# Two spectral convolution layers: x's last channels in another order, layer 1 with its weights moving, and the coefficients loaded through two queues

### Which function is being tuned?

```python
# layer 0: group norm, 32x32 low modes, coefficients through proj
Wc = einsum('or,rijc->oijc', proj, coeff_real) + 1j * einsum('or,rijc->oijc', proj, coeff_imag)
x_ft = rfftn(gn(x), axes=(-2, -1))
out_modes = einsum('bcij,oijc->boij', x_ft[:, :, :32, :32], Wc)
x = x + irfftn(out_modes padded with zeros, s=(512, 512))
# layer 1: group norm, 12 low and 12 high rows of modes, 12 columns
x_ft = rfft2(gn(x))
lo = einsum('bixy,ioxy->boxy', x_ft[:, :, :12, :12], w1)
hi = einsum('bixy,ioxy->boxy', x_ft[:, :, -12:, :12], w2)
x = x + irfft2(lo and hi padded with zeros)
# gn: 16 groups of 2 channels, (v - mean) / sqrt(var + 1e-5)
```

### What does the change do?

It has three parts.

1. x's tail: TensorE does both halves of the last row transform before the column transform ahead of it, each of the three selections of modes (`take`) has a PSUM bank of its own, and the moments come before the last selection. VectorE takes the means after the first half of coefficient unit 0 and turns unit 1 after the spectra instead of before the means.
2. The coefficients: SyncE issues quadrants 0 and 1 of each unit, ScalarE quadrants 2 and 3 on its own queue.
3. Layer 1: the input modes are now the stationary operand and the weights the moving one, 24 matmuls of 192 columns in three PSUM tiles in place of 144 of 4 columns in one. Each tile is transposed by VectorE into SBUF and picked out by ScalarE into `o1`, and each third of `o1` is then transposed by its own matmul. The first inverse of layer 0's result is cut 3, 4 and 1 in place of 4, 2 and 2, and its work is put in another order around it.

```diff
@@ -244,6 +244,8 @@
         ym = sb("ym", 512)
         proj_in = ym[:, 0:C]
+
+        o1w = [(turn, 0), (turn, 512), (ym, 0)]
         sq_wide, dc_wide = ym[:, 0:P], ym[:, P:2 * P]
         sqs = junk_s[:, 0:NP]
         ymd = sb("ymd", 2)
@@ -265,15 +267,15 @@
         t1 = psum("t1")
         fa = [pa[:, 0:512], pa[:, 512:1024]]
         ft, zb = pb[:, 0:512], pb[:, 512:1024]
-        taken = [m0, m1]
+        taken = [m0, m1, t1]
         ymix = [pb[:, 0:512], pb[:, 512:1024], m1[:, :], pa[:, 512:1024]]
-        inv0 = [pa[:, 0:512], pb[:, 0:512]]
+        inv0 = [(0, pa, 0, 3), (3, pb, 0, 4), (7, pb, 512, 1)]
         sx = m0
         lin = t1
-        o1p = m1
-        o1t = pa
+
+        o1p = [m1[:, :], t1[:, :], pa[:, 0:512]]
         g_rows = [pb[:, 0:512], pb[:, 512:1024]]
         yb = [t0[:, :], t1[:, :], pa[:, 0:512], pa[:, 512:1024], m0[:, :], m1[:, :]]
...
@@ -422,9 +425,9 @@
                 elif slot < NS - 2:
                     sp.wait_ge(s_mix, 2 * (NR + slot - RING0 + 1))
                 elif slot < NS:
-                    sp.wait_ge(s_l1, 1)
+                    sp.wait_ge(s_l1, 3)
                 else:
-                    sp.wait_ge(s_o1t, 1)
+                    sp.wait_ge(s_o1t, 3)
                 sp.dma_start(xbuf(slot), xv[ORDER[q]]).then_inc(s_x[slot], 16)
             sp.dma_start(const[:, 0:SOON], table[:, 0:SOON]).then_inc(s_soon, 16)
@@ -439,12 +442,12 @@
             sp.wait_ge(s_sqa, 2 * used)
             sp.wait_ge(s_sqd, 2 * used)
             for u in range(HEAD):
-                load_w0(sp, u, (0, 2, 1, 3))
+                load_w0(sp, u, (0, 1))
             sp.wait_ge(s_sqd, NSQ_D)
             sp.dma_start(junk_d[:, :], col_inv).then_inc(s_ci, 16)
             for u in range(HEAD, NU):
                 sp.wait_ge(s_mix, 2 * (max(n for n in range(u) if RING[n] == RING[u]) + 1))
-                load_w0(sp, u, (0, 2, 1, 3))
+                load_w0(sp, u, (0, 1))
             sp.wait_ge(s_mix, 2 * NR)
             load_w1(sp, range(4))
             sp.wait_ge(s_lx, 1)
...
@@ -472,15 +475,16 @@
                 if half:
                     last.then_inc(s_fa, 1)
-            def last_row_transform(s):
-                pe.wait_ge(s_rows, s - 1)
-                pe.wait_ge(*loaded(2 * s))
-                for n in range(2):
-                    pe.wait_ge(*loaded(2 * s + 1, half=n))
-                    for j in (2 * n, 2 * n + 1):
-                        for i in range(2):
-                            last = row_part(s, i, j)
-                last.then_inc(s_fa, 1)
+            def last_row_transform(s, half):
+                if half == 0:
+                    pe.wait_ge(s_rows, s - 1)
+                    pe.wait_ge(*loaded(2 * s))
+                pe.wait_ge(*loaded(2 * s + 1, half=half))
+                for j in (2 * half, 2 * half + 1):
+                    for i in range(2):
+                        last = row_part(s, i, j)
+                if half:
+                    last.then_inc(s_fa, 1)
             def turn_rows(s):
                 pe.wait_ge(s_rows, s + 1)
...
@@ -617,30 +622,27 @@
                 if n == 1:
                     last.then_inc(s_tot, 1)
-            def layer1():
-                pe.wait_ge(s_w1, 4 * 16)
-                pe.wait_ge(s_prod, 2)
-                for yq in range(3):
-                    for m in range(K1):
-                        for j in range(4):
-                            kx = 4 * yq + j
-                            last = nc.tensor.matmul(o1p[32 * j:32 * j + 32, 48 * yq + 4 * m:48 * yq + 4 * m + 4],
-                                                    w1_of(0, P, [[K1 * K1, C]], K1 * m + kx),
-                                                    const[:, 48 * kx + 4 * m:48 * kx + 4 * m + 4],
-                                                    start=True, stop=True)
+            def layer1(yq):
+
+
+                for half in range(2):
+                    for j in range(4):
+                        kx, col = 4 * yq + j, 192 * half
+                        last = nc.tensor.matmul(o1p[yq][32 * j:32 * j + 32, col:col + 192],
+                                                const[:, 48 * kx + 24 * half:48 * kx + 24 * half + 32],
+                                                w1_of(0, P, [[K1, 6], [K1 * K1, C]], 6 * K1 * half + kx),
+                                                start=(half == 0), stop=True, skip_group_check=True)
                 last.then_inc(s_l1, 1)
-            def inverse_input1():
-                pe.wait_ge(s_o1, 1)
-                for yq in range(3):
-                    last = nc.tensor.matmul(pa[64:64 + L1_ROWS, 512 + P * yq:512 + P * yq + P],
-                                            o1[:, 48 * yq:48 * yq + 48], con("ident"), start=True, stop=True)
-                last.then_inc(s_o1t, 1)
+            def inverse_input1(yq):
+                pe.wait_ge(s_o1, yq + 1)
+                nc.tensor.matmul(pa[64:64 + L1_ROWS, 512 + P * yq:512 + P * yq + P], o1[:, 48 * yq:48 * yq + 48],
+                                 con("ident"), start=True, stop=True).then_inc(s_o1t, 1)
             def inverse_rows(q):
                 if q == 0:
                     pe.wait_ge(s_inv, 16)
-                    pe.wait_ge(s_csb, 2)
+                    pe.wait_ge(s_csb, 3)
                     pe.wait_ge(s_blank, 1)
                 if q >= 2:
                     pe.wait_ge(s_lo, q - 1)
...
@@ -676,16 +678,16 @@
                 if s == HALF + 1:
                     take(0)
             turn_rows(NP - 2)
+            last_row_transform(NP - 1, 0)
+            last_row_transform(NP - 1, 1)
             col_transform(NP - 2)
-            last_row_transform(NP - 1)
+            turn_rows(NP - 1)
             take(1, (0,))
-            turn_rows(NP - 1)
+            col_transform(NP - 1)
             take(1, (1,))
-            col_transform(NP - 1)
+            moments()
             take(2)
-            moments()
             own_spectra()
-            own_input1()
             for g in range(NB // 2):
                 for f in range(2):
                     if (g, f) == (3, 1):
@@ -695,19 +697,25 @@
                     for b in (2 * g, 2 * g + 1):
                         mix(b, f)
                 if g == 0:
+                    own_input1()
                     own_energy()
                 if g == 2:
                     pe.wait_ge(s_ym, 8)
                     added_spectra(0, 4)
             pe.wait_ge(s_ym, 16)
+            inverse_input0(0)
             added_spectra(6, 8)
-            inverse_input0(range(0, 4))
+            added_input1(0)
             totals(1)
-            inverse_input0(range(4, 6))
-            added_input1()
-            inverse_input0(range(6, 8))
-            layer1()
-            inverse_input1()
+            added_input1(1)
+            inverse_input0(1)
+            inverse_input0(2)
+            pe.wait_ge(s_w1, 4 * 16)
+            pe.wait_ge(s_prod, 2)
+            for yq in range(3):
+                layer1(yq)
+            for yq in range(3):
+                inverse_input1(yq)
             inverse_rows(0)
             inverse_rows(1)
             for q in range(C):
...
@@ -807,14 +815,20 @@
                     copy_spectra(0)
             s = NP - 1
             copy_cols(s - 1)
+            used = (NS - 1) // 2 + 1
+            act.wait_ge(s_fa, used)
+            act.wait_ge(s_sqa, 2 * used)
+            act.wait_ge(s_sqd, 2 * used)
+            for u in range(3):
+                load_w0(act, u, (2, 3))
+            copy_rows(s)
             copy_halves(s - 1)
-            copy_rows(s)
+            copy_cols(s)
+            load_w0(act, 3, (2, 3))
+            copy_halves(s)
+            load_w0(act, 4, (2, 3))
             copy_spectra(1)
-            copy_cols(s)
-            copy_halves(s)
             copy_spectra(2)
-            act.wait_ge(s_rs, 3)
-            act.wait_ge(s_xt, 1)
             act.wait_ge(s_rs, 3)
             act.wait_ge(s_xt, 1)
             for f in range(2):
@@ -827,6 +841,8 @@
                     for b in (2 * g, 2 * g + 1):
                         act.wait_ge(s_mix, mixed(b - 2, f))
                         scale_x(b, f)
+                    if unit_of(2 * g, f) - 2 + NR < NU:
+                        load_w0(act, unit_of(2 * g, f) - 2 + NR, (2, 3))
                 products(2 * g - 2)
                 products(2 * g - 1)
             act.wait_ge(s_sx, 2)
@@ -834,22 +850,28 @@
             energy(1, 0, 6).then_inc(s_ea, 1)
             products(NB - 2)
             products(NB - 1)
+            act.wait_ge(s_cst, 1)
+            copy(csb[0:64, 0:384], pa[0:64, 0:384]).then_inc(s_low1, 1)
             act.wait_ge(s_sx, 3)
             act.wait_ge(s_ea, 1)
             energy(2, 6, NB).then_inc(s_ea, 1)
-            act.wait_ge(s_cst, 1)
-            copy(csb[0:64, 0:512], inv0[0][0:64, :]).then_inc(s_low1, 1)
             act.wait_ge(s_r1, 1)
             act.wait_ge(s_lint, 2)
             act.wait_ge(s_zero, 1)
```

(61 more changed lines are left out.)

### What does the profiler show before the change?

One profiled execution on the slowest core, in us unless ns is written; L12 is line 12 of the kernel. 1 busy time (PEld: TensorE's weight loads), 2 busy tenths in 40 slices (PEclk: granted clock), 3 DMA queues, 4 the chain that ended last, 5 costly groups with the idle time before them and its releaser, 6 DMA issues.

```text
span 309.6 us, 4277 instructions; the slowest of 8 cores (301.0 to 309.6 us)
## 1 busy us (share of the span) xinstructions
PE 237.1 (77%) x1620; PEld 128.4 (41%) x1620; DVE 171.4 (55%) x270; ACT 99.7 (32%) x207; POOL 19.5 (6%) x43
## 2 busy tenths in 40 slices
PE   0459988888999893975794499999999999995000
PEld 0113443334543453853474345554555545543000
DVE  0314334433453654846610159999999999998000
ACT  1234666555675522584411012112121121210000
POOL 0000000000000000688000000000000000000000
PEclk9989999999999997585555579999999999999555
DMA  6999999999999999679997299999999999999992
GB/s 162 310 339 358 330 344 338 341 339 349 346 327 326 314 253 249 166 169 237 229 237 322 91 379 225 312 313 313 341 363 399 351 349 356 346 344 355 352 394 123
DMA packets 13892, 93.59 MB, mean 302 GB/s; under 512 B 1968, under 2 KB 2096, under 8 KB 3248
## 3 DMA queue, kind: packets, MB, share of 16 engines
q1 hardware_dynamic: 8976, 59.77, 61.6%
q10 hardware_dynamic: 4896, 33.56, 32.0%
HBM read 59.76 MB, written 33.55 MB: 301 GB/s over the span
## 4 chain that ended last, share of the span: by engine, by line
DMA 24%; issue 19%; DVE 18%; PE 16%; SPq 14%; ACT 1%; DVEq 0%; ACTq 0%
DVE xres L989 15%; DMA xres<-in_x_dram 11%; SPq L411 11%; DMA xres<-n_L_conv_coeff_imag_dram 9%; PE pa L460 4%; DMA xres<-n_L_conv_coeff_real_dram 3%; SPq L393 2%; PE m L627 2%; PE pb L649 1%; DVE xres L922 1%; PE m L546 1%; DVE gs L981 1%; PE pb L500 1%; PE pb L572 1%; PE pa L608 1%
## 5 line engine op out<-in xcount | busy, mean ns | idle before, releaser
L460 PE MATMUL pa<-xres,const 128*64 128x512 f32 x256 | 65.8, 640 | 22.5 <-DMA xres<-in_x_dram 22.5
L870 DVE SCALAR_TENSOR_TENSOR junk_d<-xres 128x1024 bf16<-128x1024 f32 x34 | 41.7, 1225 | 70.0 <-DMA xres<-in_x_dram 69.4
L721 ACT ACTIVATE gs<-pb 128x512 fp32r<-128x512 f32 x32 | 19.4, 607 | 97.4 <-PE m L664 30.5
L649 PE MATMUL pb<-spec,zall 112*32 112x512 f32 x256 | 37.4, 660 | 0.7 <-issue 0.7
L460 PEld LDWEIGHTS pa<-xres,const 128*64 128x64 f32 x256 | 17.7, 144 | 48.5 <-issue 48.2
L730 ACT ACTIVATE junk_a<-xres 128x1024 bf16<-128x1024 f32 x30 | 31.6, 1054 | 7.0 <-DMA xres<-in_x_dram 6.5
L989 DVE TENSOR_TENSOR xres<-t,xres 128x512 f32<-128x512 f32 x42 | 26.9, 683 | 1.7 <-PE t L664 1.4
L922 DVE STREAM_TRANSPOSE xres<-xres 128x1024 f32<-128x1024 f32 x16 | 18.9, 1221 | 15.7 <-DMA xres<-n_L_conv_coeff_imag_dram 11.1
L989 DVE TENSOR_TENSOR xres<-m,xres 128x512 f32<-128x512 f32 x42 | 26.9, 682 | 0.3
L989 DVE TENSOR_TENSOR xres<-pa,xres 128x512 f32<-128x512 f32 x40 | 25.6, 682 | 0.3
L981 DVE TENSOR_TENSOR gs<-pb,gs 64x512 fp32r<-64x512 f32 x32 | 22.2, 695 | 3.7 <-ACT gs L721 2.8
(11 more groups left out here) (110 smaller groups left out, 206.5 us busy)
## 6 DMA issues: line engine op xcount, KB each, us to landing
xres<-in_x_dram SPq DMA_DIRECT2D x43, 1024.0 KB, 31.9
out_dram<-xres ACTq DMA_DIRECT2D x29, 1024.0 KB, 26.7
xres<-n_L_conv_coeff_real_dram SPq DMA_DIRECT2D x16, 256.0 KB, 24.1
xres<-n_L_conv_coeff_imag_dram SPq DMA_DIRECT2D x16, 256.0 KB, 16.8
out_dram<-xres ACTq DMA_DIRECT2D x4, 512.0 KB, 5.1
xres<-in_L_conv_w_real_dram SPq DMA_DIRECT2D x2, 576.0 KB, 15.8
xres<-in_L_conv_w_imag_dram SPq DMA_DIRECT2D x2, 576.0 KB, 18.5
xres<-in_x_dram SPq DMA_DIRECT2D x2, 512.0 KB, 32.4
```

The source lines that it names most:

```text
L460: return nc.tensor.matmul(fa[s % 2][64 * i:64 * i + 64, :], con("row_dft", 64 * j, 64), xres[:, at:at + W], start=(j == 0), stop=(j == NJ ...
L649: last = nc.tensor.matmul(g_rows[q % 2][32 * t:32 * t + 32, :], lhs, row_inv[0:INV_K, H * (t % 2):H * (t % 2) + H], start=True, stop=True)
L721: return nc.scalar.activation(dst, src, ACT.Copy, scale=scale)
L870: nc.vector.scalar_tensor_tensor(junk_d[:, :].bitcast(BF16), xs, 1.0, xs, ALU.mult, ALU.mult, accum_out=sq[:, col:col + 1]).then_inc(s_sqd, 1)
```

### What were the times without the change?

| | before |
|---|---|
| median of 3 runs | 308.38 us (307.43 to 310.88) |
| profiled execution, its own time | 311.67 us |
| span of its slowest core | 309.6 us |
| PE busy | 237.1 us (77%) |
| VectorE (DVE) busy | 171.4 us (55%) |
| ScalarE (ACT) busy | 99.7 us (32%) |
| GpSimd (POOL) busy | 19.5 us (6%) |
| DMA | 93.59 MB, mean 302 GB/s |

### What was expected?

The prediction took bytes through the DMA engines to set the end, so only idle DMA time could be won: 308.4 us less 11.7 (4.2 and 7.5), with about 1 us returned, gives 297.5 us, range 291 to 303.

### What happened to the run time?

Change in run time: -1.2%.

| | before | after |
|---|---|---|
| median, measured in turns on the same chip | 309.65 us (307.43 to 311.35) | 306.13 us (304.19 to 310.12) |
| ratio after/before | | 0.9884, 95% interval 0.9857 to 0.9911 |
| span of the slowest core | 309.6 us (core 2) | 304.0 us (core 0) |
| PE busy | 237.1 us | 230.0 us |
| DMA | 93.59 MB, mean 302 GB/s | 93.56 MB, mean 308 GB/s |

What follows compares the result with a forecast made beforehand.

Steps and rivals of the forecast that it cites:

- Layer 1, 11.9 us to an estimated 4.9, a gain of 7 us: Layer 1's small matmuls, 162.93 to 174.86 us: 4608 moving columns at mixing's rate would take 4.9 us, giving back 7 us.
- The DMA gap ahead of the last stage: From 163 to 177 us, loads of x wait for layer 1: 7.5 us of DMA time lost, to be won back.
- The first mixing comes 4 to 5 us earlier and closes the gap from 128 to 136 us: At x's tail, means taken after half of unit 0 start mixing earlier, closing nearly all of a 4.2 us DMA gap.
- free or better: Coefficient loads over two queues: no cost in the sum; more won if they fill the loads better than 240 GB/s.
- ScalarE's own issues fall into its idle time: At the coefficients' loads: issuing them from ScalarE uses time in which it is idle; no us given.
- The sentence on the other side of the forecast: ScalarE issues too late or delays x's copies; units land several us later; time stays 309 us; within 1% had chance 0.05.
- the first gap: From 128 to 136 us, DMA share 0.47, 4.2 us lost: unit 5 of the coefficients waits for unit 0's mixing.
- An earlier start pays only as far as it removes idle DMA time: At the last stage: bytes set the end, so starting earlier gains only the idle DMA time before it, together 11.7 us.
- the bound: Bytes set the end; an earlier start pays only by removing idle DMA time ahead of it.
- The two gaps: Idle DMA time from 128 to 136 us (4.2 us) and from 163 to 177 us (7.5 us), together 11.7 us.

### Why was the prediction wrong?

The main cause of the measured outcome: the new layer 1, with the work reordered around it, saves about 8 us, and the split of the coefficients' loads over two queues gives 5 of them back. With the new layer 1 and that order alone the kernel took 302.6 us (ratio to before 0.9735); with everything but the split 301.1 us (0.9725); with the split as well 306.1 us (0.9884). With only units 0 to 4 of the coefficients put back on SyncE it took 302.4 us (0.9796), with only units 5 to 7 put back 306.1 us (0.9901): most of the loss arises in the first five units.

How it arises. A unit is 1 MB of coefficients in four quadrants of 32 partitions, and VectorE can turn it (transpose it for the mixing) only when all four are in. SyncE queues its quadrants 0 and 1 of units 0 to 4 from 88 us on, behind x. ScalarE's program comes to its quadrants 2 and 3 of units 0 to 2 only at 108.2 us (core 0; 108.7 as the mean), and to those of units 3 and 4 at 114.0 and 115.8. So ten quarter units lie ahead that complete no unit. ScalarE's queue then moves its first byte only at 115.2 us, 6.3 to 6.8 us after its first issue on each core, and SyncE's queue moves about 1.3 MB in between. After that the two queues share the DMA engines, so that ScalarE's half of unit 0 is under way until about 119.1 us. The DMA engines are busy all the time, but from 108 to 113 us SyncE's queue is alone, writes partitions 0 to 63 alone once x is in, and moves 196 GB/s (mean of eight cores) where all four quadrants from one queue move 250. VectorE turns unit 0 at 121.0 instead of 114.6 us, the first mixing and the refills of the ring follow late, the DMA engines idle in between (share 0.82 from 128 to 136 us, against 1.02 with one queue), and the last unit is turned at 149.3 instead of 143.8 us. The last stage starts a fixed 23.5 us after that, in each of the eight kernels that have the whole new layer 1 (23.4 to 23.7), and runs 127 to 129 us in all ten traces. Which part of the loss belongs to the late start, to the queue ahead and to the lower rate was not parted.

Point by point:

- **Layer 1, 11.9 us to an estimated 4.9, a gain of 7 us: right in size, by some luck.** It took 4.3 to 4.4 us on every core. The 11.9 us were those of the slowest core; the mean of the eight was 10.4. That makes 6.1 us, and yet the way from the last unit's turn to the first store fell by 8.6. Another 1.7 us is TensorE's clock: before, core 2 was granted 0.50 from 163 to 177 us and the first rows of the inverse took 3.69 us (3.65 to 3.69 on the eight cores); after, core 0 was granted 1.00 (its levels are 1.2 and 2.4 GHz) and they took 1.99 (1.98 to 1.99). With the multiplication left out they took 3.5 us or more again on seven cores, so the full clock there goes with the new matmuls ahead of them. The last 0.8 us was not traced. The luck is in the scale: mixing's 1024 columns in 1.08 us were read at a granted clock of 0.50. At 1.00 the same rows took 0.65, which would have given an estimate of 2.9 us. A new tile took 1.57 us at 0.50 (core 3, first tile) and 1.57 at 1.00 (core 5, third tile), so at 1.00 something other than the columns that the forecast counted sets its time. No run shows what. The new layer 1 with its order around it moved the time by 2.65%, about 8 us of 309.
- **The DMA gap ahead of the last stage closes: right, and oversized.** From 163 to 177 us the mean share of the cores rose from 0.58 to 0.93. The forecast took 7.5 us of idle time from the slowest core; the mean share gives 14 x 0.42 = 5.9.
- **The first mixing comes 4 to 5 us earlier and closes the gap from 128 to 136 us: the step that failed.** The means did stop waiting for unit 1, but they now waited for unit 0, all four quadrants of it even for its first half, and that was turned 6.9 us later than before. The spectra were turned at 125.8 us instead of 123.2, SyncE issued the load of unit 5, the first that waits for a slot of the ring, at 131.5 instead of 129.6, and the mean DMA share from 128 to 136 us was 0.82 after 0.76. Without the split the same order turned the spectra at 118.8, 4.4 us earlier than before and as forecast, with a share of 1.02. So it was the split, entered in the sum as free or better, that was mis-sized: it cost 5 us.
- **"ScalarE's own issues fall into its idle time": true, and the wrong question.** What an issue costs its engine was weighed; where its bytes then stand in the order of the DMA engines was not. The sentence on the other side of the forecast named just this (ScalarE's issues too late behind x, each unit several us later) and had it undo all of layer 1's gain. It undid more than half of it.
- **The size of the first gap, 4.2 us: read from one core.** The DMA share from 128 to 136 us was 0.47 on the slowest core, and 0.76 as the mean of all eight. As a mean the gap was 8 x 0.24 = 1.9 us, so even closed it was worth less than half of the term.
- **"An earlier start pays only as far as it removes idle DMA time": left open for the last stage, and in keeping with the stage before it.** From first store to end all kernels take 126.9 to 129.4 us, whether the first store leaves at 167.1 or at 178.4 us, so that the end follows the start nearly one for one. A test that left out layer 1's multiplication was meant to part the two readings. It moved the first store by 2 us only, and cannot. On the way to the last unit the bound fits: with all coefficients on SyncE the tail's order let the load of unit 5 go 3.6 us earlier (123.9 against 127.5), the DMA share from 128 to 136 us was 0.94 without that order and 1.02 with it, and the last unit came only 0.7 us earlier.

Without the split the time would have been inside the stated range of 291 to 303: everything else took 301.1 us. That is still 3.6 us above the forecast 297.5. The two gaps as means of the cores are 1.9 + 5.9 = 7.8 us instead of 11.7, and 309.65 - 7.8 gives an estimated 301.9 us.

The Trainium skill, "SBUF — State Buffer", section "Door 1: The DMA port swizzle", says that partitions 0 to 63 are reached through no more ports than 0 to 31, half of the sixteen, and gives 196 GB/s for one transfer of 1 MiB to 0..63. The traces agree in kind: here 256 KB transfers, each to 32 partitions, moved 176 to 210 GB/s on the eight cores from 108 to 113 us, 196 as the mean, and 246 when the first queue's quadrants were 0 and 2 instead of 0 and 1. Yet that kernel took 306.6 us, so giving the rate back did not give the time back while unit 0 stayed late (120.6 us).

### What carries over to other kernels?

Here a second queue for the loads added no bandwidth, as the DMA engines were busy without it (share 1.02 from 108 to 113 us with one queue), and it took order away: a unit that needed bytes from both queues was whole when the later queue was, and what the earlier queue held ahead was in its way. Issue what is needed first as a whole, from one queue, in turns over both halves of the partitions. Whether a second issuing engine pays where the first can't issue fast enough was not tried. Matmuls with a few moving columns are worth turning round: 144 of 4 columns became 24 of 192 and took 4.3 us instead of 10.4. Before a gap of one core's trace goes into a sum, take its mean over all cores: the two gaps were 11.7 us on the slowest and 7.8 as a mean.

### What did the runs show that was not expected?

- A queue that gets work while another is full comes in late, and then takes its share. In the changed kernel ScalarE's queue moved its first byte 6.3 to 6.8 us after its first issue, after about 1.3 MB of SyncE's queue. With the halves issued at about 95 us it was 3.6 to 4.4 us and again 1.3 MB as the mean (1.1 to 1.4); with SyncE's held back, so that its queue was nearly empty, 1.0 to 2.2 us.
- The second queue's share comes from whatever the first still has to bring, here x. With ScalarE's halves of the coefficients issued from about 95 us on instead of 108, x's sum of squares was ready at 124.3 us instead of 112.4 (mean of the cores), and the kernel took 311.8 us.
- Both queues started together at 108 us, with whole units, gained nothing either (306.6 us): the DMA engines had a share of only 0.54 from 108 to 113 us, since hardly any coefficient stood behind x when x ran out.
- A tail that is 3.8 us faster to the spectra moved the first store by 0.8 us. The refills went out earlier, but the DMA engines were nearly full already, and the last unit landed hardly sooner.
